# Second attention: PSUM banks divided 3 and 3 between the units of the maxima and the scores, in place of 2 and 4

## The edit

Which bank a unit and a score tile use.

The units from number 20 on (15 + 5, the first one issued in the loop's pass of the first chunk of scores) rotate through banks 0, 1 and 3; earlier ones alternate between 0 and 1 as before. The scores rotate through 4, 5 and 6, so that a score waits for the exponential three tiles back, not four. The projections also use bank 3, so unit 20 waits for the last of them.

```diff
-                if k >= 2:
-                    pe.wait_ge(S["a_max"], k - 1)
+                if k == UNITS + UNITS_AHEAD:
+                    pe.wait_ge(S["proj_done"], 2 * NCH * B)
+                if last_unit_in_bank(k) >= 0:
+                    pe.wait_ge(S["a_max"], last_unit_in_bank(k) + 1)
                 q0 = CH * c + P * t
-                mm(ps[:, k % 2, 0:MAXU[u][1]], qst[b][0:96, q0:q0 + P], ...
+                mm(ps[:, unit_bank(k), 0:MAXU[u][1]], qst[b][0:96, q0:q0 + P], ...
...
-                if k >= 4:
-                    pe.wait_ge(S["s_exp"], k - 3)
-                mm(ps[:, 3 + k % 4, 0:CH], kst[b][:, P * j:P * j + P], qst[b][:, CH * c:CH * c + CH],
+                if k >= 3:
+                    pe.wait_ge(S["s_exp"], k - 2)
+                mm(ps[:, 4 + k % 3, 0:CH], kst[b][:, P * j:P * j + P], qst[b][:, CH * c:CH * c + CH],
...
-                    A(ex[:, k % EX], ps[:, 3 + k % 4, 0:CH], ACT.Exp).then_inc(S["s_exp"], 1)
+                    A(ex[:, k % EX], ps[:, 4 + k % 3, 0:CH], ACT.Exp).then_inc(S["s_exp"], 1)
...
-                V.reduce_max(mx[:, n % 2, t, u:u + 1], ps[:, k % 2, 0:MAXU[u][1]], AX.X).then_inc(S["a_max"], 1)
+                V.reduce_max(mx[:, n % 2, t, u:u + 1], ps[:, unit_bank(k), 0:MAXU[u][1]], AX.X).then_inc(S["a_max"], 1)
...
+def unit_bank(k):
+
+    return k % 2 if k < UNITS + UNITS_AHEAD else (0, 1, 3)[k % 3]
+
+
+def last_unit_in_bank(k):
+
+    return max([j for j in range(max(0, k - 5), k) if unit_bank(j) == unit_bank(k)], default=-1)
```

More of the change, by code:

```diff
@@ L648, in max_scores @@
                 k = 15 * n + i
-                if k >= 2:
-                    pe.wait_ge(S["a_max"], k - 1)
+                if k == UNITS + UNITS_AHEAD:
+                    pe.wait_ge(S["proj_done"], 2 * NCH * B)
+                if last_unit_in_bank(k) >= 0:
+                    pe.wait_ge(S["a_max"], last_unit_in_bank(k) + 1)
                 q0 = CH * c + P * t
-                mm(ps[:, k % 2, 0:MAXU[u][1]], qst[b][0:96, q0:q0 + P], kst[b][0:96, MAXU[u][0]:MAXU[u][0] + MAXU[u][1]],
+                mm(ps[:, unit_bank(k), 0:MAXU[u][1]], qst[b][0:96, q0:q0 + P], kst[b][0:96, MAXU[u][0]:MAXU[u][0] + MAXU[u][1]],
                    start=True, stop=True).then_inc(S["a_mm"], 1)
```

## The program it belongs to

```python
q = _conv1x1(x, Wq, bq).reshape(b, c, n)
k = _conv1x1(x, Wk, bk).reshape(b, c, n)
v = _conv1x1(x, Wv, bv).reshape(b, c, n)
scores = jnp.einsum('bci,bcj->bij', q, k)
attn = jax.nn.softmax(scores, axis=-1)
out = jnp.einsum('bcj,bij->bci', v, attn)
...
x = x + _L1_conv_ref(_gn(x), ...)
```

## Where the time went without the edit

| | |
|---|---|
| median of 3 runs | 432.15 us (431.18 to 433.54) |
| the profiled execution | 430.13 us, span 428.3 us |
| busy: TensorE (PE) / its weight loads (PEld) | 376.6 us (88%) / 268.8 us (63%) |
| busy: VectorE (DVE) / ScalarE (ACT) / GpSimd (POOL) | 328.6 (77%) / 263.7 (62%) / 238.5 us (56%) |
| the maxima on VectorE, L1184 | 180, 633 ns each, 109.6 us |
| the exponentials on ScalarE, L932 | 216, 494 ns each, 91.4 us |
| idle of weight loads before units (L652) | 43.8 us, 29.7 us of it ended by VectorE's maxima |
| idle of ScalarE before exponentials | 56.6 us, 56.3 us of it ended by the scores (L692) |

### Profiler output for the unedited kernel

How to read it: one execution, slowest core, us unless ns; L and a number is a source line. 1 busy time by engine, 2 the same in 40 slices (tenths; PEclk the granted TensorE clock), 3 DMA queues, 4 the chain that set the end, 5 groups by cost and what they waited for, 6 DMA issues and landing times.

```text
span 428.3 us, 7232 instructions
## 1 busy us (share of the span) xinstructions
PE 376.6 (88%) x2467; PEld 268.8 (63%) x2467; DVE 328.6 (77%) x585; ACT 263.7 (62%) x601; POOL 238.5 (56%) x222
## 2 busy tenths in 40 slices
PE   1897997798989999977789988999999999999995
PEld 1685786698988798965447644545555555455442
DVE  5976447878888888878685668888888888888833
ACT  2455275488888788875163775655555655645572
POOL 4729422656566647553420046776686668667761
PEclk9999798599999999999996899999999999999999
DMA  4000720620100010100000000000000000000000
GB/s 137 0 2 0 98 62 0 91 69 5 45 25 26 11 41 5 45 2 0 0 2 0 0 2 1 7 2 5 5 6 1 7 6 2 5 5 6 2 5 11
DMA packets 3156, 7.95 MB, mean 19 GB/s; under 512 B 752, under 2 KB 1136, under 8 KB 2960
## 3 DMA queue, kind: packets, MB, share of 16 engines
q1 hardware_dynamic: 3120, 7.49, 8.0%
HBM read 1.47 MB, written 0.59 MB: 5 GB/s over the span
## 4 chain that ended last, share of the span: by engine, by line
PE 57%; DVE 21%; POOL 7%; ACT 7%; issue 6%; DMA 1%; SPq 0%; DVEq 0%; ACTq 0%; POOLq 0%
PE ps L709 11%; PE ps L652 10%; PE ps L692 6%; PE ps L589 5%; PE ps L551 4%; PE ps L576 4%; PE ps L440 3%; POOL rsum L402 3%; POOL prob L383 3%; DVE es L1205 3%; ACT yt L847 3%; DVE small L1184 3%; PE ps L563 2%; DVE small L1116 2%; PE ps L461 2%
## 5 line engine op out<-in xcount | busy, mean ns | idle before, releaser
L1184 DVE TENSOR_REDUCE small<-ps 128x1 f32<-128x512 f32 (+1 forms) x180 | 109.6, 633 | 31.0 <-PE ps L652 30.2
L932 ACT ACTIVATE ex<-ps 128x384 f32<-128x384 f32 x216 | 91.4, 494 | 56.6 <-PE ps L692 56.3
L421 POOL TENSOR_TENSOR es<-ex 128x384 f32<-128x384 f32 x58 | 60.4, 1041 | 78.4 <-PE ps L711 44.5
L652 PE MATMUL ps<-kst,qst 96*128 96x512 f32 (+1 forms) x180 | 74.5, 438 | 1.6 <-DVE small L1184 1.3
L402 POOL TENSOR_TENSOR rsum<-rsum,prob 128x576 f32<-128x576 f32 x36 | 48.8, 1356 | 36.5 <-DVE rsum L1138 36.5
L709 PE MATMUL ps<-ex,vst 128*32 128x384 f32 x432 | 60.9, 497 | 7.8 <-DVE es L1205 7.4
L424 POOL TENSOR_TENSOR es<-es,ex 128x384 f32<-128x384 f32 x58 | 60.3, 1039 | 4.5
L652 PEld LDWEIGHTS ps<-kst,qst 96*128 96x128 f32 x180 | 33.1, 194 | 43.8 <-DVE small L1184 29.7
L711 PE MATMUL ps<-es,wts 128*32 128x384 f32 x144 | 60.0, 498 | 0.0
L692 PE MATMUL ps<-qst,kst 98*128 98x384 f32 x216 | 50.8, 343 | 1.8 <-ACT qst L921 1.8
L383 POOL TENSOR_SCALAR prob<-prob,small 128x576 f32<-128x576 f32 x18 | 32.4, 1798 | 34.9 <-DVE small L1123 34.9
(11 more groups left out here) (147 smaller groups left out, 611.1 us busy)
## 6 DMA issues: line engine op xcount, KB each, us to landing
prob<-prob SPq DMA_DIRECT2D x12, 252.0 KB, 2.8
mrest<-mst SPq DMA_DIRECT2D x6, 144.0 KB, 5.8
wts<-in_w SPq DMA_DIRECT2D x1, 857.5 KB, 5.9
mst<-mst SPq DMA_DIRECT2D x4, 192.0 KB, 4.6
x<-in_x SPq DMA_DIRECT2D x2, 288.0 KB, 4.1
out<-res SPq DMA_DIRECT2D x12, 48.0 KB, 1.5
wh<-wl SPq DMA_DIRECT2D x4, 108.0 KB, 3.9
wrst<-wl SPq DMA_DIRECT2D x6, 36.0 KB, 2.1
```

The costliest lines, as they stand in the source:

```text
L421: own(nc.gpsimd.tensor_tensor(v, ex[:, k % EX], ex[:, (k + 1) % EX], ALU.add))
L652: mm(ps[:, k % 2, 0:MAXU[u][1]], qst[b][0:96, q0:q0 + P], kst[b][0:96, MAXU[u][0]:MAXU[u][0] + MAXU[u][1]], start=True, stop=True).then_in ...
L932: A(ex[:, k % EX], ps[:, 3 + k % 4, 0:CH], ACT.Exp).then_inc(S["s_exp"], 1)
L1184: V.reduce_max(mx[:, n % 2, t, u:u + 1], ps[:, k % 2, 0:MAXU[u][1]], AX.X).then_inc(S["a_max"], 1)
```

## Measured

Change in run time: +0.5%.

The kernel with the change takes 433.99 us (median of 20 runs, 432.23 to 436.79); the kernel before, run beside it, 432.56 us (median of 20, 430.04 to 436.24). The ratio on record is 1.005, interval 1.0027 to 1.0073: slower by 1.2 to 3.2 us. The two medians alone would give 1.003. The profiled execution took 432.23 us, span 430.4 us.

A forecast was written before the change was run, and what follows sets the result against it. The prediction took TensorE's in-order queue, 28.63 us busy in 30, to pace the second attention's twelve chunks. Its terms: 432.15 - 3.6 (third unit bank) + 5.5 (lost score bank) + 0.3 (last chunk) = 434.3 us, range 430.0 to 438.5.

The forecast's parts named there:

- No work goes away, only waits move, and they are on the path: Second attention: arithmetic stays the same, only waits move; TensorE has no later idle time to absorb the score's wait.
- The third bank for the units is worth 0.3 us a chunk: Unit behind three scores, held by VectorE: wait of 0.2 to 0.35 us goes, 12 times, about 3.6 us less.
- The lost score bank costs 0.35 to 0.6 us a chunk: Third score of the step after the sums' copy waits for a late exponential: 0.5 us in eleven chunks, 5.5 us more.
- The last chunk may lose 0.3 us: Last chunk of the second attention, which has no units: may lose 0.3 us.
- The way to a faster kernel: At the held score, VectorE is behind, late exponential costs only 0.2 us a chunk: about 429.5 us; faster by over 0.5%: 0.20.
- one more short wait of a unit going away: In TensorE's chunks, a further short unit wait vanishes; part of the faster case's 429.5 us, with no size given.
- the score term: Scores' lost fourth bank, at the copy of the finished sums: 0.5 us in eleven chunks, 5.5 us more.

## Review

### Why the prediction was right

The main cause of the measured slowdown (ratio 1.005) is one exponential in each chunk that sits behind a waiting copy. ScalarE copies the finished sums of the previous chunk between the fifth and the sixth exponential; ScalarE is idle for 1.23 us before the copy, which waits for TensorE, and the sixth exponential waits with it. With three score banks the ninth score of the chunk needs exactly that exponential's bank. It starts 0.83 us after the first score of its step; with four banks the unit behind it (a matmul of the maxima) already starts after 0.53 us. With the copy moved one exponential later, and nothing else changed, the changed kernel took 428.05 us in place of 433.99, and a chunk 14.42 us in place of 15.01.

Point by point:

- *No work goes away, only waits move, and they are on the path.* Right. A kernel with the lost score bank alone (three for the scores, two for the units) kept the full wait in its period (15.33 us against 14.75); nothing behind it absorbed any.
- *The third bank for the units is worth 0.3 us a chunk.* Right in size: taking it out of the changed kernel lengthened the period by 0.32 us, and with the copy moved, from 14.42 to 14.75, by 0.33 us. The forecast counted it 12 times. The last chunk has no units left to run ahead, so 11 chunks have it: about 3.5 us, where 3.6 was forecast.
- *The lost score bank costs 0.35 to 0.6 us a chunk, taken as 0.5, 11 times.* The mechanism was right, and the size a little low: the stretch from the first copy to the last holds all 11 waits. With the copy behind the fifth exponential it is longer than with the copy behind the sixth, by 159.01 - 152.55 = 6.46 us with three unit banks and by 162.13 - 155.73 = 6.40 us with two, 0.58 to 0.59 us each. The term was 5.5 us and measured 6.4. The score itself comes about 0.48 us late, close to the 0.5 us of the forecast. What was missing is the weight load of the unit behind the held score. In the trace of the changed kernel it starts at 312.07, 0.11 us after the held score, and takes 0.19 us, and so the unit's matmul comes 0.29 us after the score's and not some 0.18 us.
- *The last chunk may lose 0.3 us.* Right: with two unit banks and the copy behind the sixth exponential, three score banks cost 155.73 - 155.42 = 0.31 us in the whole stretch against four.
- *The way to a faster kernel: VectorE is late there anyway, and the late exponential costs only 0.2 us.* It did not happen; the cost was almost three times that. Its 429.5 us also counted on one more short wait of a unit going away, for which the forecast named no row; 0.2 us in eleven chunks against 3.6 us gives 430.8 us.

The terms as measured give -3.5 + 6.4 + 0.3 = 3.2 us more, at the upper end of what the runs have (1.2 to 3.2 us); 2.2 us was forecast. That 434.3 us came within 0.3 us of the median is partly luck: the score term was 0.9 us too low, and the medians, 1.4 us apart, show less than the chunks cost, in part by the clock of the runs. The mean granted clock of a run goes from 0.941 to 0.969 on record; it is 0.963 on average in the 20 runs of the changed kernel and 0.957 in the later 25 of the kernel before (the 20 beside the changed kernel have no clock on record). At 0.965 to 0.967 there are ten runs of the changed kernel, median 433.31 us, and four of the kernel before, median 429.9 us: 3.4 us more.

The profiled pair differs by 2.1 us only, 430.4 against 428.3, because its first copy came earlier in the changed kernel (266.01 against 267.55 us). That lead goes with TensorE's clock from 228 to 266 us, around the projections of the second image, which is another in each execution. Kernel before and kernel after, windows (clock third from the end, as the mean of a stretch that can hold both levels, 2.4 and 1.2 GHz):

```profile
228.00:250.00 22.00, 18.90 (x74) 13.37 (x73) 13.37 (x25) 14.06 (x29) 0.00 (x0) 0.77 0.00 0
250.00:266.00 16.00, 15.04 (x88) 8.26 (x88) 12.75 (x22) 9.85 (x25) 10.99 (x11) 1.00 0.01 2
```

```profile
228.00:250.00 22.00, 18.84 (x81) 12.62 (x80) 14.20 (x27) 15.30 (x33) 0.41 (x1) 0.92 0.00 1
250.00:266.00 16.00, 15.08 (x90) 7.82 (x91) 12.92 (x23) 8.76 (x21) 11.93 (x12) 0.89 0.00 1
```

The kernel before with only the copy moved runs the same instructions as the kernel before up to the first copy, and there the clock was 0.77 and then 0.79; its first copy came at 269.42 us, 1.87 us later.

The new banks by themselves did next to nothing to that early stretch. The changed kernel with the copy moved happened to have the same clock there as the kernel before. Its windows, then the first score in the kernel before, then in this kernel:

```profile
228.00:250.00 22.00, 19.01 (x74) 13.27 (x72) 12.68 (x24) 14.05 (x29) 0.00 (x0) 0.77 0.00 0
250.00:266.00 16.00, 14.93 (x89) 8.19 (x88) 13.69 (x23) 9.81 (x25) 11.04 (x11) 1.00 0.01 2
```

```profile
250.07 0.79 PE L692 MATMUL ps<-qst,kst 98*128 98x384 f32 x3 [1.76 <-ACT qst L921]
```

```profile
249.57 0.49 PE L654 MATMUL ps<-kst,qst 96*128 96x512 f32 x1 [1.58 <-ACT qst L902]
250.07 0.79 PE L694 MATMUL ps<-qst,kst 98*128 98x384 f32 x3
```

The unit at 249.57 is the first in the new banks and waits for the last projection, and still the first score starts at 250.07 in both. The first copy came at 267.49 us, against 267.55. So the first chunk gained only 0.06 us from the new banks, though it has a unit's wait too: kernels with three score banks and the copy in its old place took 17.92 us from the first score to the first copy with three unit banks and 18.30 us with two. The lost score bank took back most of that in this chunk, so that the change comes to 3.62 - 0.06 = 3.6 us at equal clock, an estimate from the two pairs of traces and close to the 3.4 us above. The whole kernel took 425.4 against 428.3 us of span in this pair, 2.9 us less, and the stretch of the chunks has 2.84 us of them. What stays open is a rest in the ratios: the kernels with three score banks came out 0.1 to 0.6% lower than their chunks alone would give, for three of the four more than the interval of the ratio allows. The clock of the runs accounts for part of it, as above; how much of it is not shown.

The Trainium skill, "Perfetto Trace Analysis", section "Optimization Strategy", says that the same gap repeating on the engine that should be saturated can mean too few buffers. The trace agrees for the units: the idle 0.35 us of the weight load before one unit in each chunk went with the third bank. Its section "Matmul Optimizations" advises to use all eight PSUM banks. Here the use of a bank in itself was worth nothing: with the copy moved, the kernel that left a bank unused had the period of the one that used it for a fourth score tile, 14.75 us. It is worth something only where it ends a wait, as for the units, 0.32 us a chunk.

### What to carry to other kernels

A ring of buffers between two in-order engines needs as many slots as are in flight at its worst moment, and that moment comes where the consumer waits for something else in the middle of its stream. Before a slot is taken away, list every foreign instruction in the consumer's stream, read when it ends, and ask which item is stuck behind it and who needs that item's slot. Here moving that instruction by one item made the fourth slot unnecessary in the steady chunks. The period of the steady chunks in one trace settles differences of 0.3 us that ten whole runs leave unclear.

### What the runs showed that was not expected

- A semaphore wait of TensorE cost more here than the wait. The held score's weight load did not run ahead of its matmul: both start at 311.96, after 0.64 us without a weight load where TensorE's matmuls show 0.32 us of idle. The next unit's weight load started 0.11 us after the score's, and its matmul stood 0.29 us behind the score's, where matmuls of these scores follow each other after about 0.17 us. So about 0.1 us goes on top of the 0.48 us that the score itself was late. The kernel with three score and two unit banks shows the same, 312.95 and 313.23. The Trainium skill, "TensorE: Matmul & The Clock Gate", section "Architectural detail: the array is 16× 32×32, not 1× 128×128", says that TensorE's queue can pull weight loads ahead of matmuls in flight. The trace agrees where nothing waits (the unit's load at 314.27, its matmul at 314.44); it shows no such overlap across a wait.
- Two waits of TensorE in the same chunk, 2.7 us apart (a score at 312.95, a unit at 315.63), added up without loss: the third unit bank was worth 0.32 us with the score's wait and 0.33 us without it.
